# Score banks, output bank and step placement in the attention of layers 0, 1 and 3

### What is the reference?

```python
scores  = q @ k.T * scale + bias          # 256 x 256 per head; layer 0 subtracts a large mask
weights = softmax(scores, axis=-1)        # layer 1: causal, 256 + 128 key columns for the two query tiles
out     = concat_heads(weights @ v)
out     = out @ Wo + bo                   # layers 1 and 3 only
x       = x + tanh(gate) * out
```

### What does the change do?

Four things change in the attention of layers 0, 1 and 3. The scores rotate over three PSUM banks, 0, 1 and 5 (head 15 takes bank 1), and PE waits for the row minimum of the head that last used the bank. Both halves of the output share bank 4, so that each waits for the copy of the half before it. The copies of the output come one step later, the transposes of it too, and the steps behind them two. The eight split instructions go from steps 0, 2, ..., 14 to 4, 6, 7, 8, 10, 12, 13, 14, and the two copies of the values from steps 11 and 13 to 9 and 11.

```diff
+        SBANKS = [(0, 1, 5)[k % 3] for k in range(NH - 1)] + [1]
+        SBACK = [min(d for d in range(1, NH) if SBANKS[(k - d) % NH] == SBANKS[k]) for k in range(NH)]
...
         def scores_pe(pe, layer, b, k, r):
             s = att[layer]
-            reached(pe, s.sm, b, NH, k - 1)
+            reached(pe, s.sm, b, NH, k - SBACK[k] + 1)
...
-                mm = pe.matmul(psum[:, k % 2, qt * SEQ:qt * SEQ + n], q[:, qt * P:(qt + 1) * P], kk[:, 0:n],
+                mm = pe.matmul(psum[:, SBANKS[k], qt * SEQ:qt * SEQ + n], q[:, qt * P:(qt + 1) * P], kk[:, 0:n],
...
-                ins = dve.tensor_tensor_reduce(Srow[:, k % RS, qt, 0:n], psum[:, k % 2, qt * SEQ:qt * SEQ + n],
+                ins = dve.tensor_tensor_reduce(Srow[:, k % RS, qt, 0:n], psum[:, SBANKS[k], qt * SEQ:qt * SEQ + n],
...
             if g % 2 == 0:
-                reached(pe, s.oc, b, 2, g // 2 - 1)
+                reached(pe, s.oc, b, 2, g // 2)
...
-                    mm = pe.matmul(psum[32 * j:32 * j + 32, 4 + g // 2, g % 2 * SEQ + q0:g % 2 * SEQ + SEQ],
+                    mm = pe.matmul(psum[32 * j:32 * j + 32, 4, g % 2 * SEQ + q0:g % 2 * SEQ + SEQ],
...
-            dve.tensor_copy(OTs[:, 2 * half:2 * half + 2, :], psum[:, 4 + half, :].rearrange("p (g t) -> p g t", g=2)
+            dve.tensor_copy(OTs[:, 2 * half:2 * half + 2, :], psum[:, 4, :].rearrange("p (g t) -> p g t", g=2)
...
         PV_AT01 = T_LAG + QUAD
-        OCOPY_AT = (PV_AT01 + QUAD, PV_AT01 + 3 * QUAD - NH)
+        SPLIT_AT = (4, 6, 7, 8, 10, 12, 13, 14)
+        OCOPY_AT = (PV_AT01 + QUAD + 1, PV_AT01 + 3 * QUAD - NH + 1)
         OTRANS_AT = OCOPY_AT[1] + 1
-        YNORM_AT, YTRANS_AT, WO_AT = OTRANS_AT + 1, OTRANS_AT + 3, OTRANS_AT + 5
+        YNORM_AT, YTRANS_AT, WO_AT = OTRANS_AT + 2, OTRANS_AT + 4, OTRANS_AT + 6
...
-            if later and k % 2 == 0:
-                split_pool(pool, layer, b + 2, k // 2)
-            if nxt and k in (11, 13):
-                values_pool(pool, layer, b + 1, 1 - r, (k - 11) // 2)
+            if later and k in SPLIT_AT:
+                split_pool(pool, layer, b + 2, SPLIT_AT.index(k))
+            if nxt and k in (9, 11):
+                values_pool(pool, layer, b + 1, 1 - r, (k - 9) // 2)
```

### What does the profiler show before the change?

One profiled execution on the slowest core, in us unless ns is written; L12 is line 12 of the kernel. 1 busy time (PEld: TensorE's weight loads), 2 busy tenths in 40 slices (PEclk: granted clock), 3 DMA queues, 4 the chain that ended last, 5 costly groups with the idle time before them and its releaser, 6 DMA issues.

```text
span 2824.0 us, 39891 instructions
## 1 busy us (share of the span) xinstructions
PE 2366.6 (84%) x12748; PEld 1730.8 (61%) x12748; DVE 1095.2 (39%) x3421; ACT 954.1 (34%) x2221; POOL 647.5 (23%) x855
## 2 busy tenths in 40 slices
PE   3887587899999976998998799999996599629992
PEld 2564355557777754666665566688883266528882
DVE  5886467211111134455455521010005577502222
ACT  2774366111111113454544321222222277302220
POOL 2761484400000021000000040000005176040104
PEclk7998798899999988999999699999998799659996
DMA  7680674113444432000000210045542466035553
GB/s 140 113 175 17 101 122 78 55 44 114 157 166 166 171 108 69 1 1 2 0 0 1 79 67 32 0 153 195 195 156 67 61 109 99 0 125 192 199 187 123
DMA packets 134382, 271.30 MB, mean 96 GB/s; under 512 B 14096, under 2 KB 118588, under 8 KB 125696
## 3 DMA queue, kind: packets, MB, share of 16 engines
q1 hardware_dynamic: 115840, 117.65, 19.5%
q0 software_dynamic: 18432, 152.33, 14.5%
HBM read 214.04 MB, written 56.36 MB: 96 GB/s over the span
## 4 chain that ended last, share of the span: by engine, by line
PE 68%; POOL 7%; DVE 7%; DMA 7%; issue 6%; ACT 4%; SPq 0%; DVEq 0%; POOLq 0%; ACTq 0%
PE psum L1685 19%; PE psum L1696 12%; PE psum L1500 7%; PE psum L1514 6%; PE psum L1001 3%; PE psum L1046 2%; DMA parts<-HT 2%; PE psum L1113 2%; PE psum L1061 2%; DMA arena<-yrows,Srow 2%; PE psum L558 2%; POOL arena L1658 2%; PE psum L847 2%; PE psum L618 2%; PE psum L994 2%
## 5 line engine op out<-in xcount | busy, mean ns | idle before, releaser
L1685 PE MATMUL psum<-arena 128*128 128x256 f32 (+1 forms) x2400 | 540.6, 384 | 6.1 <-DMA arena<-in_f3r,Srow 4.3
L1685 PEld LDWEIGHTS psum<-arena 128*128 128x128 f32 (+1 forms) x2400 | 441.3, 188 | 96.2 <-issue 22.0
L1696 PE MATMUL psum<-arena 128*128 128x256 f32 x1504 | 348.2, 384 | 0.0
L1696 PEld LDWEIGHTS psum<-arena 128*128 128x128 f32 x1504 | 275.3, 190 | 54.5 <-issue 22.3
L518 DVE CUSTOM_DVE_ANT_0 Srow<-psum,biasL 128x256 f32<-128x256 f32 (+1 forms) x768 | 266.1, 397 | 108.2 <-PE psum L501 101.5
L1751 DVE TENSOR_TENSOR arena<-arena,psum 128x256 f32<-128x256 f32 x224 | 94.2, 421 | 504.2 <-ACT arena L1729 504.2
L571 ACT ACTIVATE PTb<-psum 128x512 f32<-128x512 f32 (+1 forms) x384 | 210.2, 558 | 118.6 <-PE psum L558 116.5
L558 PE MATMUL psum<-ident,Srow 128*128 128x128 f32 x1408 | 225.4, 280 | 25.2 <-POOL Srow L532 11.3
L1641 POOL COPY Srow<-Srow 128x1 uint32 (+1 forms) x64 | 11.9, 186 | 958.7 <-ACT arena L1710 503.2
L501 PE MATMUL psum<-arena 96*128 96x256 bf16 (+1 forms) x768 | 148.5, 277 | 96.1 <-DMA arena<-parts 66.6
L1729 ACT ACTIVATE arena<-psum 128x256 f32<-128x256 f32 x224 | 85.9, 383 | 365.9 <-PE psum L1685 365.8
(11 more groups left out here) (258 smaller groups left out, 3159.3 us busy)
## 6 DMA issues: line engine op xcount, KB each, us to landing
arena<-parts SPq DMA_DIRECT2D x288, 128.0 KB, 6.1
arena<-xrows SPq DMA_DIRECT2D x64, 256.0 KB, 2.8
yrows<-arena SPq DMA_DIRECT2D x64, 256.0 KB, 2.1
parts<-HT SPq DMA_DIRECT2D x32, 384.0 KB, 3.2
parts<-arena SPq DMA_DIRECT2D x16, 384.0 KB, 3.2
xrows<-arena SPq DMA_DIRECT2D x1, 5888.0 KB, 22.7
arena<-in_f2s SPq DMA_DIRECT2D x2, 2180.0 KB, 10.9
arena<-in_w SPq DMA_DIRECT2D x6, 512.0 KB, 3.7
```

Of the source, the lines that this page charges most:

```text
L1685: mm = pe.matmul(psum[0:w, bank + n % 2, 0:GT], wv[:, kc, k * P:k * P + w], XT[:, s, kc, :], start=(kc == 0), stop=(kc == DC - 1))
L1696: mm = pe.matmul(psum[:, 4 + s, t * D:(t + 1) * D], hidT[0:w, k, t * P:(t + 1) * P], d[0:w, k, :], start=(k == 0), stop=(k == nf - 1))
```

### How fast was the old version?

| What | Value |
|---|---|
| Time, median of 3 runs | 2822.82 us (2822.25 to 2825.64) |
| Profiled execution, its time / its span | 2825.72 us / 2824.0 us |
| Busy share of the span | PE 84%, PEld 61%, DVE 39%, ACT 34%, POOL 23% |
| First and last score matmul (L501) | 56.0 and 2411.3 us |
| Score matmuls L501, 768 of them | 148.5 us busy, 96.1 us idle before them |
| Score rows L518 on DVE, 768 | 266.1 us busy, 108.2 us idle before them |
| Transposes L558 on PE, 1408 | 225.4 us busy, 25.2 us idle before them |
| Differences L535 on POOL, 128 | 137.1 us busy, 1071 ns each |

### Did it help?

The kernel needs nearly the same time, 0.47% more.

The changed kernel takes 2835.15 us (median of 7 runs, 2829.56 to 2838.65), against 2822.25 us (7 runs, 2818.07 to 2826.57) for the kernel before: a ratio of 1.0047, 95% interval 1.0031 to 1.0062. It is slower by about 13 us, where 24 us less was forecast.

A forecast was written before the change was run, and what follows sets the result against it. Coupling between in-order engines, none full, was taken as the bound. About 1.3 us a batch in layers 0 and 1 and 0.6 in layer 3, 3.2 us times some 7.5 batches, gave about 24 us: 2798 us, range 2778 to 2820.

The forecast's parts named there:

- The bound: Attentions of layers 0, 1, 3: a batch can gain at most its gap to TensorE's busy time, 2.5, 2.6, 1.3 us.
- GpSimd's stall: First split waits 3.0 to 3.2 us a batch for a write, closing layer 0's loop; at step 4 it goes.
- The third bank: Scores: TensorE runs one head further, easing its row minimum wait, 12.2 us in three batches of layer 0.
- The moved steps: Output copy one step later finds its data ready, ending VectorE's wait of 6.1 us in 60; no engine gets more work.
- The way to be slower that the forecast named: Single output bank: later copies hold the values' product 0.7 us twice a batch, 34 us at most, about 2840; slower 0.10.
- The sum: Three layers: about 1.3 us a batch in layers 0 and 1, 0.6 in layer 3; 3.2 times some 7.5, about 24.

### Why was the prediction wrong?

The main cause of the slower time is the place of the update of x. Moving the final steps put it, 1.5 us of VectorE in layers 1 and 3, into step 14, next to the output copy of 0.7 us and ahead of the row minimum of head 15. TensorE needs that minimum before it may overwrite head 15's bank with the scores of head 1 of the next batch, and stood still for 2.0 us a batch; in five of six such batches of layer 3 the granted clock was lower behind that wait, 0.57 for 4 us in one of them. With the update alone moved on by one step, behind the minimum of head 15, the kernel took 2812.39 us instead of 2835.15, and its ratio to the kernel before went from 1.0047 to 0.9975. With all the final steps put back it was 0.9944 (intervals 0.9957 to 0.9993 and 0.9928 to 0.9961), so the other moved steps cost little.

- **The bound.** The forecast was that a batch can at most fall to TensorE's busy time (19.4 of 20.7 us in layer 3), taken as fixed. It is not fixed: behind a wait of 2 us the granted clock fell, and the same matmuls then kept TensorE busy for 20.75 us. A layer 3 batch grew by 3.63 us, 2.25 of it idle time and 1.38 slower matmuls. The one middle batch of that layer whose clock stayed at 1.00 took 22.8 us, the others 23.9 to 24.4.
- **GpSimd's stall.** GpSimd splits queries and keys into bf16 parts, and waited about 3 us a batch for the write of the parts before. The forecast was that this wait closes the loop of layer 0. The wait went, as said, but with the scores put back into two banks layer 0 then took 20.2 us a batch, as before (20.0), so no gain shows in the middle batches. A gain shows at the start of each layer: with two score banks and the moved steps, the first batch's output transposes came 26.4, 23.9 and 25.9 us after the first scores of layers 0, 1 and 3 with the splits and the copies of the values moved and one output bank, and 29.2, 28.5 and 28.1 us without these. That the splits give it is read from a wait, and was not tested alone: the first batch of layer 1 lost 5.4 us on TensorE waiting for GpSimd's differences before the change, and none after it.
- **The third bank.** The forecast priced TensorE's wait for the row minimum in layer 0 at 12.2 us in three batches; that row is of its weight loads, and its matmuls waited only 5.0 us there. That TensorE runs one head further ahead was right, and mis-sized: against two banks, with all else equal, layer 0 went from 20.24 to 19.55 us a batch, 0.7 where 1.3 were forecast for bank and splits; in layer 3, where 0.6 was forecast, bank and splits with the old steps gave 0.1. At the turn of the batch it gives no slack at all, since head 15 and the next head 1 share bank 1 at a distance of two heads, as with two banks.
- **The moved steps.** This step failed. The forecast looked only at the copy ("a step later finds its data ready") and added that no engine gets more work. VectorE's wait for the values' product did go, but the steps behind the copy moved by two, and the update's new place was not followed to the instruction behind it. With the kernel before and only the steps moved, the time was 2854.35 us, 1.3% more. TensorE's output transposes now also wait for the copy, 0.6 us in most batches of layers 0 and 3, where the kernel before shows no such wait of its matmuls. The way to be slower that the forecast named did have the longer burst at step 14, but let it hold the values' product through the single output bank, at 0.7 us a copy; it held the scores instead, and longer, while the values' product has no wait for a copy in any of the three layers.
- **The sum.** 24 us were forecast, with 18 us for a batch of layer 1, whose middle batches in fact took 18.0 to 19.2. With the steps put back and everything else of the change kept, the gain was 0.6%, about 16 us, most of it at the start of each layer and not in the middle batches, where it was expected.

What stays open: whether another bank for head 15 would have taken the wait away with the update left where it was; no such kernel was run. With product and update both one step earlier the time was that of the kernel before; in layer 3 TensorE still waited 1.0 us for the minimum of head 15 and 0.7 us ahead of the product. Nor did a run take apart what is left of the moved steps once the update stands at 15: a layer 3 batch took 21.3 us then and 20.7 with all steps put back, and the output transposes waited for the copy in the first, 0.6 us a batch, and not in the second.

### What carries over to other kernels?

When a step is moved in a pipeline of engines that run in order, ask what now stands behind it on its engine and who waits for that, above all at the turn of a loop, where a rotation of buffers has its shortest distance. More buffers give slack only at the places where the distance in fact grows. A wait on TensorE has to be priced with the clock behind it, and a stall that vanishes from the list of waits has to be shown to have bounded something before it is counted as a gain.

### What did the runs show of the hardware?

Behind the first output transposes of a layer, the lower clock came after waits of TensorE of 1.6 to 2.1 us, and once of 3.0 us, and not after those of 0.5 to 1.5 us; and not after each of the long ones. A wait of 1.59 us in layer 1 of the changed kernel with its scores back in two banks was followed by it (0.50 from 2.0 to 4.0 us behind the wait), one of 1.69 us in layer 1 of the kernel with product and update one step earlier was not. In layer 1 of the changed kernel three batches in a row had such a wait, and only the middle one lost clock (the form is that of the windows above):

```profile
371.64:391.52 19.88, 15.88 (x165) 12.02 (x165) 13.02 (x72) 12.84 (x34) 15.68 (x27) 1.00 0.75 121
391.52:412.75 21.23, 17.34 (x165) 12.75 (x165) 13.13 (x72) 12.84 (x34) 15.67 (x27) 0.92 0.77 119
412.75:432.62 19.87, 15.88 (x165) 12.00 (x165) 12.99 (x72) 12.84 (x34) 14.60 (x25) 1.00 0.68 110
```

The batch that did is 1.35 us longer than the one ahead of it, with 1.46 us more busy time of TensorE. What decides between them the runs do not show.
